# Layer 0 mixing: rough reciprocals on ScalarE with a Newton step, and two products on GpSimd

### What does this kernel compute?

```python
def step(carry, kv_t):
    aa, bb, pp = carry
    kk, vv = kv_t
    uu_kk = u + kk
    p = jnp.maximum(pp, uu_kk)
    e1 = jnp.exp(pp - p)
    e2 = jnp.exp(uu_kk - p)
    y = (e1 * aa + e2 * vv) / (e1 * bb + e2)
    ...
    return ((aa_n, bb_n, pp_n), y)
...
x = x + jax.nn.sigmoid(r) * y
h2 = _ln(x, ln2_g, ln2_b)
h2s = _shift(h2, time_shift)
kk = jnp.square(jax.nn.relu(h2s @ Wck))
kv = kk @ Wcv
rr = jax.nn.sigmoid(h2s @ Wcr)
x = x + rr * kv
```

### What was edited?

`read_q` copies `q` once into a flat buffer, takes `ln(SMALL * (q + 1))` and `ln(SMALL * (q + bonus))`, and from these rough reciprocals by `exp(ln(SMALL) - ln(...))`. VectorE refines each with one Newton step, which leaves it with its sign turned; the sign goes away in the factors behind. The last two products of `y`, by the reciprocal and by `r`, move from VectorE to GpSimd (`gated`), which runs them between the first eight and the last eight gathers of a batch.

```diff
-        ones = room.sb("ones", 1)
+        small_bonus, neg_bonus = room.sb("small_bonus", KD), room.sb("neg_bonus", KD)
+        small, log_small = room.sb("small", 1), room.sb("log_small", 1)
...
+        q_flat = room.sb("q_flat", KD, T + 1)
+        near_inv = room.sb("near_inv", KD, T)
+        near_den = room.sb("near_den", KD, T)
...
         def q_at(i, k, first):
-            return scan[:, first:first + T, B * k + i]
+            return scan[:, first:first + T + 1, B * k + i]
...
-            def gather(i):
-                if i >= 2:
+            def gated(i):
+                pool.wait_ge(chain, ONE + CHAIN * (i + 1))
+                nc.gpsimd.tensor_tensor(y[:], y[:], near_den[:], ALU.mult).then_inc(y_divided, 1)
+                pool.wait_ge(y_divided, ONE + i + 1)
+                pool.wait_ge(r_in, ONE + DMA * (i + 1))
+                nc.gpsimd.tensor_tensor(y[:], y[:], r_sb[:], ALU.mult).then_inc(y_ready, 1)
+
+            def gather(i, first, end):
+                if i >= 2 and first == 0:
                     pool.wait_ge(combined, ONE + i - 1)
-                for n in range(TOP0):
+                for n in range(first, end):
                     for t in range(TT):
                         nc.gpsimd.indirect_dma_start(
                             rows[:, own_rows(i, n, t), :], None, io.y0_scratch,
                             bass.IndirectOffsetOnAxis(ap=keep.slot_int[:, n, TT * i + t:TT * i + t + 1], axis=0)
                             ).then_inc(gathered[i], DMA)
 
+            gated(0)
             shifts(0)
+            gated(1)
             for i in range(B):
                 if i + 1 < B:
                     shifts(i + 1)
-                gather(i)
+                gather(i, 0, 2)
+                if i + 2 < B:
+                    gated(i + 2)
+                gather(i, 2, TOP0)
 
...
             def values(i):
-                dve.wait_ge(q_read, ONE + 2 * i + 1)
+                at = CHAIN * i
+                if i:
+                    dve.wait_ge(y_ready, ONE + i)
+                dve.wait_ge(rough_ready, ONE + 2 * i + 1)
+                for k in range(KD):
+                    last = nc.vector.scalar_tensor_tensor(out=near_inv[:, k, :], in0=q_flat[:, k, 0:T], scalar=1.0,
+                                                          in1=inv[:, k, :], op0=ALU.add, op1=ALU.mult)
+                last.then_inc(chain, 1)
+                dve.wait_ge(rough_ready, ONE + 2 * i + 2)
+                for k in range(KD):
+                    last = nc.vector.scalar_tensor_tensor(out=near_den[:, k, :], in0=q_flat[:, k, 0:T],
+                                                          scalar=bonus[:, k:k + 1], in1=den[:, k, :],
+                                                          op0=ALU.add, op1=ALU.mult)
+                last.then_inc(chain, 1)
+                dve.wait_ge(chain, ONE + at + 1)
+                nc.vector.scalar_tensor_tensor(out=near_inv[:], in0=near_inv[:], scalar=-2.0, in1=inv[:],
+                                               op0=ALU.add, op1=ALU.mult).then_inc(chain, 1)
+                dve.wait_ge(chain, ONE + at + 2)
+                nc.vector.scalar_tensor_tensor(out=near_den[:], in0=near_den[:], scalar=-2.0, in1=den[:],
+                                               op0=ALU.add, op1=ALU.mult).then_inc(chain, 1)
+                dve.wait_ge(chain, ONE + at + 3)
+                for k in range(KD):
+                    last = nc.vector.scalar_tensor_tensor(out=near_inv[:, k, :], in0=near_inv[:, k, :], scalar=-1.0,
+                                                          in1=q_flat[:, k, 1:T + 1], op0=ALU.mult, op1=ALU.mult)
+                last.then_inc(chain, 1)
+                dve.wait_ge(chain, ONE + at + 5)
                 dve.wait_ge(v_in, ONE + DMA * (i + 1))
-                nc.vector.reciprocal(inv[:], inv[:]).then_inc(chain, 1)
-                dve.wait_ge(chain, ONE + CHAIN * i + 1)
                 for k in range(KD):
-                    last = nc.vector.tensor_tensor(inv[:, k, :], inv[:, k, :], q_at(i, k, 1), ALU.mult)
-                last.then_inc(chain, 1)
-                dve.wait_ge(q_read, ONE + 2 * i + 2)
-                nc.vector.reciprocal(den[:], den[:]).then_inc(chain, 1)
-                dve.wait_ge(chain, ONE + CHAIN * i + 2)
-                for k in range(KD):
-                    last = nc.vector.tensor_tensor_scan(total[:, k, 1:T + 1], v_sb[:, k, :], inv[:, k, :], 0.0,
+                    last = nc.vector.tensor_tensor_scan(total[:, k, 1:T + 1], v_sb[:, k, :], near_inv[:, k, :], 0.0,
                                                         ALU.add, ALU.mult)
                 last.then_inc(chain, 1)
-                dve.wait_ge(chain, ONE + CHAIN * i + 4)
+                dve.wait_ge(chain, ONE + at + 6)
                 if i:
                     for half in range(2):
                         dve.wait_ge(*side.when_filled("y", i - 1, half))
                 for k in range(KD):
-                    last = nc.vector.scalar_tensor_tensor(out=y[:, k, :], in0=v_sb[:, k, :], scalar=bonus[:, k:k + 1],
-                                                          in1=total[:, k, 0:T], op0=ALU.mult, op1=ALU.add)
+                    last = nc.vector.scalar_tensor_tensor(out=y[:, k, :], in0=v_sb[:, k, :], scalar=neg_bonus[:, k:k + 1],
+                                                          in1=total[:, k, 0:T], op0=ALU.mult, op1=ALU.subtract)
                 last.then_inc(chain, 1)
-                dve.wait_ge(chain, ONE + CHAIN * i + 5)
-                nc.vector.tensor_tensor(y[:], y[:], den[:], ALU.mult).then_inc(chain, 1)
-                dve.wait_ge(chain, ONE + CHAIN * i + 6)
-                dve.wait_ge(r_in, ONE + DMA * (i + 1))
-                nc.vector.tensor_tensor(y[:], y[:], r_sb[:], ALU.mult).then_inc(y_ready, 1)
...
-            dve.wait_ge(setup_done, ONE + 4)
+            dve.wait_ge(setup_done, ONE + 6)
+            nc.vector.tensor_scalar(neg_bonus[:], bonus[:], -1.0, None, ALU.mult).then_inc(setup_done, 1)
+            dve.wait_ge(setup_done, ONE + 7)
...
             def read_q(i):
                 act.wait_ge(y_ready, ONE + i)
-                for out, shift in ((inv, ones[:, 0:1]), (den, None)):
-                    for k in range(KD):
-                        last = nc.scalar.activation(out[:, k, :], q_at(i, k, 0), ACT.Identity,
-                                                    bias=bonus[:, k:k + 1] if shift is None else shift)
-                    last.then_inc(q_read, 1)
+                for k in range(KD):
+                    last = nc.scalar.copy(q_flat[:, k, :], q_at(i, k, 0))
+                last.then_inc(q_read, 1)
+                act.wait_ge(q_read, ONE + i + 1)
+                nc.scalar.activation(inv[:], q_flat[:, :, 0:T], ACT.Ln, scale=SMALL,
+                                     bias=small[:, 0:1]).then_inc(logs_ready, 1)
+                for k in range(KD):
+                    last = nc.scalar.activation(den[:, k, :], q_flat[:, k, 0:T], ACT.Ln, scale=SMALL,
+                                                bias=small_bonus[:, k:k + 1])
+                last.then_inc(logs_ready, 1)
+                for n, out in enumerate((inv, den)):
+                    act.wait_ge(logs_ready, ONE + 2 * i + n + 1)
+                    nc.scalar.activation(out[:], out[:], ACT.Exp, scale=-1.0, bias=log_small[:, 0:1]).then_inc(rough_ready, 1)
 
```

More of the change, by code:

```diff
@@ L15 @@
+import math
 from contextlib import ExitStack
@@ L883, in layer0_mix @@
 def layer0_mix(nc, io, keep):
+    SMALL = 1e-8
     FF = 4 * D
@@ L913, in layer0_mix @@
         v_in, r_in, xn_in = room.sem("v_in"), room.sem("r_in"), room.sem("xn_in")
-        q_read, chain, y_ready = room.sem("q_read"), room.sem("chain"), room.sem("y_ready")
+        q_read, logs_ready, rough_ready = room.sem("q_read"), room.sem("logs_ready"), room.sem("rough_ready")
+        chain, y_divided, y_ready = room.sem("chain"), room.sem("y_divided"), room.sem("y_ready")
         x1_ready, x1_added = room.sem("x1_ready"), room.sem("x1_added")
@@ L920, in layer0_mix @@
         part_combined, combined = room.sem("part_combined"), room.sem("combined")
-        CHAIN = 6
+        CHAIN = 7
         block = room.block()
@@ L1066, in _ @@
             nc.vector.memset(total[:, :, 0:1], 0.0).then_inc(setup_done, 1)
-            nc.vector.memset(ones[:], 1.0).then_inc(setup_done, 1)
+            nc.vector.memset(small[:], SMALL).then_inc(setup_done, 1)
+            nc.vector.memset(log_small[:], math.log(SMALL)).then_inc(setup_done, 1)
             def values(i):
-                dve.wait_ge(q_read, ONE + 2 * i + 1)
+                at = CHAIN * i
[24 more added lines that the diff above has]
+                dve.wait_ge(chain, ONE + at + 5)
@@ L1163, in _ @@
             act.wait_ge(cols_in, ONE + DMA)
+            act.wait_ge(setup_done, ONE + 4)
             nc.scalar.activation(bonus[:], cols[:, :, 3], ACT.Exp).then_inc(setup_done, 1)
-            act.wait_ge(setup_done, ONE + 4)
```

(9 more changed lines are left out.)

### Where does the old version spend its time?

The page is one execution under the profiler, slowest core; times in us unless marked ns, Lnnn a source line. Parts: engine busy times, 40 slices in busy tenths (PEclk is TensorE's granted clock), DMA queues, the critical chain, the costliest instruction groups (busy, mean ns, idle before and its releaser), DMA issues. The chain is left out here.

```text
span 3397.7 us, 46461 instructions
## 1 busy us (share of the span) xinstructions
PE 3025.7 (89%) x14629; PEld 1833.1 (54%) x14629; DVE 2115.2 (62%) x6568; ACT 1397.8 (41%) x3126; POOL 1391.7 (41%) x981
## 2 busy tenths in 40 slices
PE   7869995999599997999999999689999668999998
PEld 4447773666355554555555545465666445555554
DVE  4659998996444524566666654522223477888886
ACT  4435664544266661344444433122332333334331
POOL 1437000556154541122222211143005599999992
PEclk9889997999799998999999997799999879999998
DMA  5667543332300001000000000312222200000000
GB/s 180 238 227 233 164 150 106 113 115 80 131 1 1 1 1 44 7 20 1 19 20 19 19 13 13 134 65 83 88 86 89 86 0 7 7 7 7 7 7 13
DMA packets 138188, 221.08 MB, mean 65 GB/s; under 512 B 12896, under 2 KB 106336, under 8 KB 137184
## 3 DMA queue, kind: packets, MB, share of 16 engines
q1 hardware_dynamic: 99136, 146.92, 13.1%
q0 software_dynamic: 18432, 50.36, 4.7%
q10 hardware_dynamic: 20384, 20.84, 1.8%
HBM read 107.45 MB, written 110.62 MB: 64 GB/s over the span
## 5 line engine op out<-in xcount | busy, mean ns | idle before, releaser
L2322 DVE CUSTOM_DVE_ANT_0 a_ps_s<-a_ps_s,a_hide_row,a_fmax 128x384 f32<-128x384 f32 (+3 forms) x512 | 248.7, 554 | 111.5 <-PE a_ps_s L2026 111.5
L3615 POOL TENSOR_TENSOR c_prod<-c_q,c_k 128x2048 f32<-128x2048 f32 x64 | 287.0, 4510 | 36.5 <-DVE c_y L3675 22.4
L3615 POOL TENSOR_TENSOR c_prod<-c_att,c_v 128x2048 f32<-128x2048 f32 x64 | 286.8, 4507 | 17.8 <-DVE c_y L3675 17.8
L2234 POOL TENSOR_SCALAR_AFFINE_SELECT a_probs<-a_probs 128x512 f32<-128x512 f32 x128 | 79.9, 636 | 478.1 <-ACT a_probs L2511 478.1
L1527 POOL TENSOR_TENSOR a_probs<-a_probs,a_causal 128x512 f32<-128x512 f32 (+1 forms) x96 | 157.6, 1651 | 203.1 <-ACT a_probs L1756 203.1
L1756 ACT ACTIVATE a_probs<-a_ps_s 128x512 f32<-128x512 f32 (+1 forms) x384 | 171.1, 536 | 112.1 <-PE a_ps_s L1396 112.1
L3449 PE MATMUL c_side<-c_w_e,c_h2T 128*128 128x512 f32 x448 | 213.2, 634 | 0.8 <-DVEq L3822 0.8
L2511 ACT ACTIVATE a_probs<-a_ps_s 128x512 f32<-128x512 f32 (+1 forms) x384 | 171.6, 534 | 74.4 <-PE a_ps_s L2048 73.5
L709 PE MATMUL p_side<-pe_w_expert,p_sortedT 128*128 x636 | 176.5, 401 | 0.0
L2899 POOL DMA_INDIRECT b_rows<-y_scratch,b_slot_int x64 | 63.2, 987 | 239.4 <-issue 239.4
L3675 DVE TENSOR_REDUCE c_att<-c_prod 128x128 f32<-128x2048 f32 x64 | 143.5, 2278 | 22.6 <-POOL c_prod L3615 22.4
(11 more groups left out here) (508 smaller groups left out, 7267.6 us busy)
## 6 DMA issues: line engine op xcount, KB each, us to landing
p_sorted_in<-sorted_scratch SPq DMA_DIRECT2D x39, 512.0 KB, 5.0
y_scratch<-p_y_out SPq DMA_DIRECT2D x39, 512.0 KB
sorted_scratch<-all_zero ACTq DMA_DIRECT2D x1, 12160.0 KB, 60.4
sorted_scratch<-all_zero SPq DMA_DIRECT2D x1, 9088.0 KB, 30.0
b_sorted_in<-sorted_scratch SPq DMA_DIRECT2D x17, 512.0 KB, 4.6
y_scratch<-b_y_out SPq DMA_DIRECT2D x17, 512.0 KB, 3.2
sorted_scratch<-all_zero ACTq DMA_DIRECT2D x1, 8192.0 KB, 38.0
all_x_res<-x SPq DMA_DIRECT2D x8, 512.0 KB, 5.4
```

Of the source, the lines that this page charges most:

```text
L2322: last = nc.vector.tensor_tensor_reduce(out=there, in0=there, in1=hide_row[:, (TT - 1 - t) * P:], scale=HD ** -0.5, scalar=fmax[i % 2][:, ...
L3615: nc.gpsimd.tensor_tensor(out, left[:, heads].broadcast_to([P, HALF, HEADS, HD]), right.broadcast_to([P, HALF, HEADS, HD]), ALU.mult).then ...
```

### What were the times without the change?

| | |
|---|---|
| time, median of 3 runs | 3397.12 us (3395.93 to 3397.33) |
| profiled execution: its time, its span | 3399.43 us, 3397.7 us |
| mean granted TensorE clock, share of full | 0.939 |
| busy over the span: TensorE, VectorE, ScalarE, GpSimd | 3025.7, 2115.2, 1397.8, 1391.7 us |
| 680 to 720 us: TensorE, VectorE, ScalarE, GpSimd busy of 40 us | 38.33, 39.41, 17.22, 23.28 us |
| granted TensorE clock, 680 to 720 us | 1.00 |
| 840 to 880 us: TensorE, VectorE busy of 40 us; clock | 23.30, 14.06 us; 0.86 |

### What did the forecast say?

The prediction took the TensorE-ScalarE loop from `up` through `read_q` to `down` to bind once VectorE was relieved: 13 us for five steady batches, plus 2 at the start, minus 1 later, 14 us in all, giving 3411 us, between 3402 and 3424.

### What happened to the run time?

The edit cost 0.92% of the run time.

The changed kernel takes 3426.99 us (median of 4 runs, 3426.00 to 3430.26) against 3396.52 us for the kernel before, measured beside it: a ratio of 1.0092, 95% interval 1.0074 to 1.0109. It is slower by some 30 us.

A forecast was written before the change was run, and what follows sets the result against it.

The forecast's parts named there:

- VectorE's relief: VectorE's loop in layer 0's steady mixing: cut by about 10 us a batch, alone giving back at most 1.68 us.
- the forecast's other way: Logarithm and exponential share one table, run under estimate; each batch loses its 1.68 us wait, kernel near 3389 us; faster: 0.10.
- The length of the new reading: ScalarE's new `read_q`: copies 2.2 us, logarithms and exponentials 4.0 to 5.0, one or two 1.28 us table loads.
- the loop: Steady batch: `up`, `read_q`, `rows_normalised`, second half of `squares`, then `down`, which waits 1.68 us for `kk`; claimed to bind.
- the upper end of the range: 3424 us for the kernel, allowing for slower matrix work after longer waits.
- the steady term: Five steady batches with a `read_q`: 1.5 to 3.8 us more each; five times 2.6 is 13 us.
- Start and end: Start, where `read_q` stands before `down` too: costs about 2 us; a later batch without `read_q`: gets back about 1 us.

### Why the kernel became slower, and where the prediction failed

The main cause: in a steady batch the new reading of `q` keeps ScalarE 9.11 us ahead of the normalised rows, where it had 6.04 us, and `down`, the batch's last matrix stage (64 matrix instructions), waits for what ScalarE does after them. The longer wait then costs TensorE half its clock at the start of `down`, 12.5 of the 30 us. With this reading alone moved ahead of the batch's first squares, and everything else of the change kept, the kernel took 3403.86 us instead of 3426.99. And the kernel before, with nothing but 4.5 us of useless squares a batch on ScalarE in that place, took 3417.55 us instead of some 3397.

The direction was forecast, slower, but 14 us slower and at most 27; it is 30. Point by point:

- **VectorE's relief buys nothing.** Right. The two reciprocals of 6.5 us are gone and VectorE waits some 4.8 us a batch for the rough values, but TensorE could have won only the 1.68 us for which it waited. Of the 10 us a batch that were reckoned as cut, about 6.7 arrived (27.4 us busy in one period of 40.8 us, against 34.1 in one of 34.7): the sixteen sums of gathered rows take 10.98 us instead of 6.79 while GpSimd multiplies. With the products back on VectorE alone these sums fell to 480 ns again and the kernel still took 3430.20 us, so this loss lies off the path. Not even the 1.68 us were won: with the reading moved ahead of the first squares VectorE idled 5.32 us ahead of each batch's rows, and `down` still waited 1.69 us, as ScalarE waited 4.70 us for GpSimd's part of the norm. So the forecast's other way, about 3389 us by these 1.68 us a batch, did not come with the reading out of the way either.
- **The length of the new reading.** Forecast 7.5 to 9.8 us with one or two table loads; measured 9.11 us with two. The period was to grow by 2.6 us for it; without the growth of `down` it grew by 3.2 us (16.1 us over five periods, forecast 13). The forecast had the old reading on the loop; before, the rows waited 1.69 us for GpSimd after it, so it had that much to spare. As the 6.04 us contain this wait, the sum is not touched by it.
- **The step that failed: the matrix work was priced at its old length.** The sum took only the wait and carried `down` as before; slower matrix work was left to the upper end of the range, without a term. Over the five batches `down` took 82.89 us instead of 70.40, so 12.5 us were missing from the sum, nearly as much as the steady term that stood in it.
- **Start and end.** The start cost 3.9 us, where the forecast put 2 on a reading that stands before `down`. Most of it is another thing: the first reading begins 2.3 us later (548.07 us instead of 545.75), as the new constants are made first, with a table load of 1.28 us behind VectorE's part of them. From there to the first batch's rows it is 0.9 us more, and from these to the second batch's `up` 0.7. GpSimd's two products take 4.7 us there where VectorE's took 2.4, and still the second reading starts 0.7 us sooner after the first than before (23.0 us against 23.7). The seventh batch, which has no reading, gave back 2.5 us (forecast 1): before, its `down` followed a wait of 2.10 us and took 15.77 us, with the clock at 0.72 over its first 6 us, and after the change it followed a wait of 1.26 us and took 14.08 us at 1.00. That too is the clock.

So 16.1 + 12.5 + 3.9 - 2.5 = 30.0 us, of which the forecast held 13 + 0 + 2 - 1 = 14.

The Trainium skill, "TensorE: Matmul & The Clock Gate", Part 1, has the throttled clock as the default state that activity releases. The traces agree: work without use in the wait holds the clock at 1.00, and the same wait left empty is followed by 0.50. The Trainium skill, "ScalarE: Activation LUTs", "Table sets: the hidden batching unit", has Ln followed by Exp under one table load, since one set holds both. This kernel's trace differs: each reading shows one load ahead of the Ln and one ahead of the Exp, 1283 ns each.

### What carries over to other kernels?

Work taken from the busiest engine is not free on the one that takes it: ask on whose loop it will stand there, and place it where that engine idles; the same instructions, moved by one call, cost 7 us instead of 30. Where the sum makes TensorE wait longer than it did, price the matrix work behind the wait at both levels of the clock, since the loss of clock can be as large as the wait. An experiment that fills a wait should take the length of its filler from a row of the same shape, and count how many instructions of the trace one product is.

### What did the runs show of the hardware?

The length of the wait ahead of `down` does not alone decide on the clock. After waits of 1.66 to 1.69 us, in the kernel before and in the one with the reading moved ahead, none of eight `down` was slow, nor the ones after 1.90 and 1.97 us; the one after 2.10 us was (15.77 us, in the kernel before); after 2.90 us all fifteen were (the change, the products put back, the kernel before with longer squares), by 1.5 to 3.1 us each and not by the same amount. But the first batch's `down`, after 3.64 us, took 14.08 us in the changed kernel and 15.77 us with the products put back, and after 2.83 us in the kernel before 15.77 us. What else enters was not tried.

A GpSimd product of 128x1024 takes 2.3 to 2.5 us (one took 3.2), twice VectorE's 1.22, and while it runs VectorE's sums with two inputs nearly stand still: 4.2 us more for sixteen sums beside 4.9 us of products. The median sum still takes 480 ns; the longest takes 3.18 us, and 0.54 us without these products. The Trainium skill, "GPSIMD Engine Reference", section 1, has the two engines share SBUF interfaces, with contention for VectorE instructions with two SBUF inputs, and the traces agree: 649 ns a sum with the products on GpSimd, 480 ns without.
